# Gates' softmax chain kept in its PSUM bank, a work plan on another table of durations, and a preference for the array form TensorE is in

**Profile.** The page is one execution under the profiler, slowest core; times in us unless marked ns, Lnnn a source line. Parts: engine busy times, 40 slices in busy tenths (PEclk is TensorE's granted clock), DMA queues, the critical chain, the costliest instruction groups (busy, mean ns, idle before and its releaser), DMA issues.

```text
span 5005.2 us, 67480 instructions
## 1 busy us (share of the span) xinstructions
PE 4571.6 (91%) x21568; PEld 2352.4 (47%) x21568; DVE 3138.7 (63%) x3955; ACT 2516.0 (50%) x4577; POOL 3389.9 (68%) x2667
## 2 busy tenths in 40 slices
PE   4899999999999999998989989999999899899886
PEld 3455555545454545454444544544444445444333
DVE  4554545454545454576767777776767677777764
ACT  3343434353434343445656656556556566465453
POOL 1665656565656565566777778777778687777766
PEclk8999999999999999999999999999999999999988
DMA  7466565756555656554344344353434353443432
GB/s 227 123 175 176 154 189 154 202 154 179 143 166 145 174 144 164 145 141 133 96 120 125 98 128 131 87 148 112 131 104 121 102 142 91 126 123 96 126 87 72
DMA packets 516174, 682.50 MB, mean 136 GB/s; under 512 B 42609, under 2 KB 371825, under 8 KB 506609
## 3 DMA queue, kind: packets, MB, share of 16 engines
q1 hardware_dynamic: 515824, 678.18, 48.9%
HBM read 323.83 MB, written 150.99 MB: 95 GB/s over the span
## 4 chain that ended last, share of the span: by engine, by line
PE 73%; DVE 10%; DMA 7%; issue 4%; ACT 4%; SPq 2%; POOL 1%; ACTq 0%; DVEq 0%; POOLq 0%
PE aux L903 25%; PE aux L995 19%; PE aux L1009 17%; PE aux L977 6%; DVE nm L1333 3%; PE aux L1021 3%; DVE h_raw L1353 2%; DMA xs<-x_after_xattn 2%; ACT probs L1193 1%; SPq L792 1%; DMA xs<-in_x 1%; DMA x_after_xattn<-xs 1%; PE aux L947 1%; DMA raw<-in_ctxT 1%; PE aux L1029 1%
## 5 line engine op out<-in xcount | busy, mean ns | idle before, releaser
L882 POOL TENSOR_TENSOR added<-added,probs 128x512 f32<-128x512 f32 x1433 | 1828.5, 1307 | 904.2 <-PE aux L1009 517.3
L1333 DVE TENSOR_REDUCE nm<-aux 128x2 f32<-128x1024 f32 x1536 | 1809.9, 1220 | 908.4 <-PE aux L977 907.5
L1193 ACT ACTIVATE probs<-aux 128x512 f32<-128x512 f32 x2151 | 1186.5, 599 | 1086.8 <-PE aux L995 1047.3
L995 PE MATMUL aux<-stack 128*128 128x512 f32 x4096 | 1430.0, 441 | 145.9 <-ACT probs L1193 61.6
L995 PEld LDWEIGHTS aux<-stack 128*128 128x128 f32 x4096 | 721.3, 193 | 1003.3 <-issue 340.4
L1009 PE MATMUL aux<-probs,v 128*32 128x512 f32 (+1 forms) x4302 | 985.2, 628 | 2.4 <-ACT probs L1193 1.3
L882 POOL TENSOR_TENSOR added_f<-added_f,probs 128x512 f32<-128x512 f32 x537 | 679.5, 1301 | 124.3 <-PE aux L1009 104.3
L977 PE MATMUL aux<-ck_hi,cq_hi 32*128 32x512 f32 (+1 forms) x3072 | 466.8, 499 | 167.9 <-DVE nm L1333 133.9
L903 PE MATMUL aux<-xT_hi,wqk 128*128 128x512 f32 x1536 | 584.1, 424 | 3.7 <-ACT v_out L1163 1.6
L977 PEld LDWEIGHTS aux<-ck_hi,cq_hi 32*128 32x128 f32 (+1 forms) x3072 | 183.8, 191 | 631.9 <-issue 607.3
L903 PE MATMUL aux<-wvo,parts 128*128 128x512 f32 x1536 | 406.6, 402 | 13.4 <-issue 9.6
(11 more groups left out here) (128 smaller groups left out, 4535.1 us busy)
## 6 DMA issues: line engine op xcount, KB each, us to landing
wqk<-w_split SPq DMA_DIRECT2D x256, 256.0 KB, 3.8
wvo<-w_split SPq DMA_DIRECT2D x64, 1024.0 KB, 7.2
parts<-h_kept SPq DMA_DIRECT2D x128, 512.0 KB, 4.2
stack<-cq_hi SPq DMA_DIRECT2D x128, 256.0 KB, 6.0
stack<-ck_hi SPq DMA_DIRECT2D x128, 256.0 KB, 6.4
v_kept<-v_out SPq DMA_DIRECT2D x128, 256.0 KB, 2.5
v<-v_kept SPq DMA_DIRECT2D x64, 512.0 KB, 6.1
h_kept<-h_hi SPq DMA_DIRECT2D x128, 256.0 KB, 2.4
```

Of the source, the lines that this page charges most:

```text
L882: pool.tensor_tensor(onto, onto, exp_buffer(T, e), ALU.add).then_inc(added_ok, 1)
L995: ins = pe.matmul(out, stack[:, g % 2, e * ph.SLOTS + ks, jt * P:(jt + 1) * P], stack[:, g % 2, e * ph.SLOTS + qs, n * HALF:(n + 1) * HALF ...
L1193: act.activation(exp_buffer(T, e), aux[:, o.bank["S", T, e], :], ACT.Exp, scale=ph.SCALE).then_inc(probs_ok, 1)
L1333: dve.tensor_reduce(nm[:, half, first:first + 2 * TT - t:TT], aux[:, b:b + 2, :], axis=AX.X, op=ALU.max, negate=True).then_inc(emptied["dv ...
```

**Starting point.**

- time, median of 3 runs: 5000.62 us (4998.94 to 5014.54)
- span of the profiled execution: 5005.2 us
- TensorE matmul busy: 4571.6 us (91%)
- GpSimd busy: 3389.9 us (68%)
- VectorE busy: 3138.7 us (63%)
- ScalarE busy: 2516.0 us (50%)
- chain that ended last, by engine: PE 73%, DVE 10%, DMA 7%, issue 4%, ACT 4%
- idle before the maxima's products (L977): 167.9 us, of it 133.9 us until VectorE's reductions
- idle before the scores (L995): 145.9 us, of it 61.6 us until ScalarE's exponentials

**Task.**

```python
x = x + tanh(g_xattn[0]) * xattn(layernorm(x), ctx_768, Wq, Wk, Wv, Wo, bo)   # 8 heads of 64
x = x + tanh(g_ffn[0]) * ffn(layernorm(x), ...)                               # 16 heads of 32

def xattn(x, context, Wq, Wk, Wv, Wo, bo):
    q, k, v = x @ Wq, context @ Wk, context @ Wv        # split in 8 heads
    out = softmax(q @ k^T * SCALE) @ v
    return out @ Wo + bo

def ffn(x, ...):
    q, k, v = heads(Wq, bq), heads(Wk, bk), heads(Wv, bv)
    q = (q / norm(q) + query_embedding) * softplus(temperature)
    h = softmax(q @ k^T / sqrt(hd)) @ v                 # (N, 512) again
    gates = softmax(h @ Wr.T + br)                      # 15 routed heads, the top 3 are kept
    sw = softmax(h @ Ws.T + bs)                         # 2 columns
    s = 2 * sw[0] * sw[0] + 2 * sw[1] * 3 * (sum of the top 3 gates)
    return (h * s) @ Wp.T + bp
```

**Patch.**

`Plan.add` no longer takes a duration; the durations come from a table with two numbers for each kind of work: how long it holds its engine, and how long it takes until the others see it done. Entering and leaving the tiled forms of the array (`PV` and `sm` by columns, `mx` by rows, all else whole) has times of its own. When `run` picks the next ready piece for TensorE, each piece that isn't in the form the array is in has 0.8 added to its wished step. The wished steps themselves are those of before.

```diff
-AT = (dict(p=[2.5, 15.14, 35.81, 48.12], over=7.63, mx0=-7.37, ...
+AT = (dict(p=[2.5, 15.14, 35.81, 48.12], over=7.63, held=0.8, mx0=-7.37, ...
...
-    LAG = {"pe": 0.2, "act": 0.17, "dve": 0.15, "pool": 0.15, "sp": 2.5}
-    LANDING = {"cz": 4, "wr": 7, ..., "ol": 4, "vl": 4, "sd": 3}
-    TILING = {"PV": "columns", "sm": "columns", "mx": "rows"}
+    TILED = {"PV": "columns", "sm": "columns", "mx": "rows"}
+    TAKES = {"pe": {"S": (0.456, 0.66), "S/f": (0.228, 0.43), "PV": (1, 1.25), "mx": (0.662, 0.77), "mx/f": (0.435, 0.545), ...
+             "act": {..., "ex": (0.485, 0.6), ...}, "dve": {..., "mxr": (1.135, 1.22), ..., "gs": (0.9, 1.0), "gm": (2.6, 2.7)},
+             "pool": {"ad": (1.24, 1.29), ...}, "sp": {..., "sd": (6, 6.6), "sd/f": (6, 3.5), "md": (1, 1.7), ...}}
+    ISSUE, SIGNAL, REFILL, ENTER, LEAVE = 0.62, 0.09, 0.107, 0.09, 0.11
+    SHARED = ("hsl", "fl")
...
-                for it in sorted(line, key=lambda x: (step[x], str(x))):
+                wanted = lambda x: (step[x] + stage(batch(x)).AT["held"] * (name == "pe" and (x[0] in self.TILED) != (tiled is not None)), str(x))
+                for it in sorted(line, key=wanted):
...
-                        if held and it[0] not in ("S", "PV", "sm", "gt"):
+                        if held and events and it[0] not in ("S", "PV", "sm", "gt"):
...
                     if name == "pe":
-                        time += 0.1 * (self.TILING.get(it[0]) != tiling) + 0.1 * (free[name] < now)
-                        tiling = self.TILING.get(it[0])
+                        mode = self.TILED.get(it[0])
+                        if mode is None:
+                            begin += max(self.LEAVE * (tiled is not None), self.REFILL * (free[name] < now))
+                        elif tiled is None:
+                            begin += self.ENTER
+                        elif mode == tiled == "columns":
+                            begin -= 0.14
+                        tiled = mode
+                    elif it[0] in self.SHARED:
+                        begin = max(now, free["pool"])
```

```diff
-        if ph.ffn:
-            for half in range(2):
-                self.add(("gm", 2 * j + half), "dve", 4, b0 + (2 if half else -4), [...])
+                    if h // 2 % NG < NG - 1:
+                        self.add(("ga", h), "dve", b + 1.2, [("gt", h)])
+                    else:
+                        part = 2 * (h // HALVES) + h % 2
+                        self.add(("gs", part), "dve", b + 1.2, [("gt", h)])
+                        self.add(("ge", part), "act", b + 1.3, [("gs", part)])
+                        self.add(("gm", part), "dve", b + 1.4, [("ge", part), ("ope", TT * j - 1)])
...
-                        act.activation(gexp[:], glog[:, it[1] % 2], ACT.Exp).then_inc(gates_exp, 1)
+                        logits = aux[:, o.bank["gt", last_gates(it[1])], 0:TT // 2 * GC]
+                        act.activation(logits, logits, ACT.Exp).then_inc(gates_exp, 1)
...
-                        dve.tensor_tensor(nm[:, 0, 0:G * TT], nm[:, 0, 0:G * TT], nm[:, 1, 0:G * TT], ALU.min).then_inc(maxima_ok, 1)
+                        if g:
+                            wait_emptied(dve, ("mt", g - 1))
+                        dve.tensor_reduce(least[:, 0:G * TT], nm[:, :, 0:G * TT].rearrange("p h t -> p t h"), axis=AX.X, op=ALU.min).then_inc(maxima_ok, 1)
```

More of the change, by code:

```diff
@@ L149, in __init__, with add @@
         self.items, self.banks = self.run()
-    def add(self, item, engine, time, step, after=()):
+    def add(self, item, engine, step, after=()):
         assert item not in self.work, item
-        self.work[item] = (engine, time, after)
+        self.work[item] = (engine, after)
         self.step[item] = step + stage(batch(item)).AT["off"].get(item[0], 0)
@@ L161, in weights @@
             begun = ("pq", 0, 0, 0) if w == 2 else None
[L162 to L165, removed]
+            self.add(("wr", w), "sp", at, [("wlo", w - 1), begun])
+            self.add(("wh", w), "act", at, [("wr", w), ("ws", w - 2)])
+            self.add(("wlo", w), "dve", at, [("wh", w), ("wlo", w - 1)])
+            self.add(("ws", w), "sp", at, [("wlo", w)])
         for c in range(4 * NG):
             j, at = c // NG, c // NG * TURN + PHASES[0].AT["split"] + 3 * (c % NG)
[L168 to L175, removed]
+            self.add(("fr", c), "sp", at, [("fl", c - 2), ("tr", j + 1, 1, NG - 1)])
+            self.add(("fh", c), "act", at, [("fr", c), ("fs", c - 1)])
+            self.add(("fl", c), "dve", at, [("fh", c), ("fl", c - 1)])
+            self.add(("fs", c), "sp", at, [("fl", c)])
+        self.add(("ci", 0), "sp", -30)
+        self.add(("ca", 0), "dve", -20, [("ci", 0)])
+        self.add(("ce", 0), "act", -20, [("ca", 0)])
+        self.add(("cd", 0), "dve", -20, [("ce", 0)])
     def change(self):
@@ L197, in attend @@
                 after = [("S", *x) for x in before[-1:]] + [("ex", *x) for x in before[-AHEAD:1 - AHEAD] if len(before) >= AHEAD] + [("sd", T // STEPS, e), ("md", T // STEPS, e)]
-                self.add(("S", T, e), "pe", 0.23 * len(ph.score_passes()), T - 1 + 0.2 * e, after)
+                self.add(("S", T, e), "pe", T - 1 + 0.2 * e, after)
                 after = [("S", T, e)] + [("ex", *x) for x in before[-1:]]
@@ L208, in attend @@
                     after += [("sm", HALVES * B - 1), ("PV", TURN * B - 1)]
-                self.add(("ex", T, e), "act", 0.48, T - 1 + 0.2 * e, after)
+                self.add(("ex", T, e), "act", T - 1 + 0.2 * e, after)
                 if ph.is_added(T):
-                    self.add(("ad", T, e), "pool", 1.24, T + 0.2 * e, [("ex", T, e), ("ad", T, e - 1), ("ad", T - 1, e), ("PV", T - T % TT)])
+                    self.add(("ad", T, e), "pool", T + 0.2 * e, [("ex", T, e), ("ad", T, e - 1), ("ad", T - 1, e), ("PV", T - T % TT)])
@@ L227, in project @@
+                self.add(("hsl", h), "dve", b + 1.2, [("hs", h), ("gt", h)])
+                self.add(("hw", h), "sp", b + 1.5, [("hsl", h)])
     def project(self, g):
@@ L233, in project @@
         at, over = ph.AT["p"][(g + 2) % NG] + (g - 2) // NG * TURN, ph.AT["over"]
-        self.add(("wl", g), "sp", 2.4, at - 3, [("pk", g - 1, 1, last_g.chunks("pk") - 1), ("pq", g - 1, 1, NG - 1)] + [("ws", i) for i in range(2)] + [("fs", 4 * NG - 1)] * ph.ffn)
+        self.add(("wl", g), "sp", at - 3, [("pk", g - 1, 1, last_g.chunks("pk") - 1), ("pq", g - 1, 1, NG - 1)] + [("ws", i) for i in range(2)] + [("fs", 4 * NG - 1)] * ph.ffn)
         for i, (n, kind) in enumerate(((0, "pq"), (0, "pk"), (1, "pq"), (1, "pk"))):
@@ L238, in project @@
                 after = [(kind, g, n, c - 1)] if c else [("wl", g), ("sd", g - 1, last_head), source(kind, n)]
-                self.add((kind, g, n, c), "pe", 0.685, b + c * over / 4 / whole, after)
+                self.add((kind, g, n, c), "pe", b + c * over / 4 / whole, after)
             b += over / 4
@@ L242, in project @@
             if kind == "pk" or not ph.ffn:
-                self.add((kind + "a", g, n), "act", 0.57 if ph.ffn else 0.49, b, done + copied)
-                self.add((kind + "l", g, n), "dve", 0.63, b, [(kind + "a", g, n), (kind + "l", g, n - 1)])
+                self.add((kind + "a", g, n), "act", b, done + copied)
+                self.add((kind + "l", g, n), "dve", b, [(kind + "a", g, n), (kind + "l", g, n - 1)])
                 continue
@@ L248, in project @@
             before += [("vp", TT * B - 1, PHASES[0].KC - 1), ("pk", NG * B - 1, 1, PHASES[0].KC - 1)] if g == NG * B else []
[L249 to L254, removed]
+            self.add(("pqa", g, n), "act", b, done + before)
+            self.add(("ss", g, n), "pe", b + 0.1, [("pqa", g, n), ("fb", 0)])
+            self.add(("ssa", g, n), "act", b + 0.2, [("ss", g, n), earlier])
+            self.add(("s2", g, n), "dve", b + 0.3, [("ssa", g, n)])
+            self.add(("s3", g, n), "act", b + 0.4, [("s2", g, n), ("s3", g, n - 1)] + copied)
+            self.add(("s3p", g, n), "pool", b + 0.5, [("s3", g, n), ("s3p", g, n - 1)])
         last = "s3p" if ph.ffn else "pql"
@@ L258, in project @@
         for e in range(ph.G):
-            self.add(("sd", g, e), "sp", 0.63 * 6, max(at + over, before) + 0.1 * e, after + [("sd", g - 1, last_head), ("sd", g, e - 1)] + [("co", g - NG * B)])
+            self.add(("sd", g, e), "sp", max(at + over, before) + 0.1 * e, after + [("sd", g - 1, last_head), ("sd", g, e - 1)] + [("co", g - NG * B)])
     def maxima(self, g):
@@ L269, in maxima @@
             after = [(queries, g, n), ("pka", g, 0), ("pka", g, 1), ("mx", g, i - 1) if i else ("mt", g - 1)]
-            self.add(("mx", g, i), "pe", 0.44 if ph.ffn else 0.66, b, after)
+            self.add(("mx", g, i), "pe", b, after)
             for p in range(2):
-                self.add(("mxr", g, i, p), "dve", 1.14, b + 0.1 * p, [("mx", g, i)])
+                self.add(("mxr", g, i, p), "dve", b + 0.1 * p, [("mx", g, i)])
         b = step + ph.AT["mxn"]
```

(94 more changed lines are left out.)

91 lines of the change are left out of this document (46 added, 45 removed), and 8 rows, old and new, of the table TAKES.

**Effect.** Change in run time: -0.29%.

| | before | after |
|---|---|---|
| time, median of 13 runs | 5010.54 us (4998.94 to 5027.65) | 4994.37 us (4978.14 to 5007.41) |
| span of the profiled execution | 5005.2 us | 4976.4 us |
| TensorE matmul busy | 4571.6 us | 4439.2 us |
| chain that ended last | PE 73%, issue 4% | PE 67%, issue 13% |

The ratio after to before is 0.9971, 95% interval 0.9958 to 0.9983: 0.3% faster, where 1.3% was forecast (4935 us). TensorE is busy for 132 us less, and yet the span is only 29 us shorter.

What follows compares the result with a forecast made beforehand. TensorE was taken to bound the kernel; 5000 us less 45 (tiled-form visits), 20 (waits) and 0 (gates' chain) gave 4935 us, 8 times in 10 between 4860 and 5035 us.

Steps and rivals of the forecast that it cites:

- TensorE sets the time: Both phases: TensorE bounds the kernel, busy 1934 of 2000 us in the first and 2005 of 2200 in the second.
- What a lone visit to a tiled form costs: On TensorE, a maxima product between two whole-array products costs about 0.2 us for entering and leaving the tiled form.
- 200 to 250 entries would go: Second phase: the preference moves 200 to 250 lone maxima products, and some sums, next to a PV, saving 40 to 50 us.
- All on the path: On TensorE: the 40 to 50 us saved on tiled-form visits all shorten the kernel's time.
- Waits: TensorE waits 195 us in the second phase, 66 in the first; durations nearer the trace order away 20 us.
- The gates' chain: 16 pieces of a few us on VectorE, which has slack: a gain of 0 to 5 us.
- The way to slower: A late piece ahead of ready ones in each of 16 batches adds 130 us: 5085 us; slower by over 0.3%: 0.18.

**Why the prediction was wrong.**

The forecast was 4935 us, and the kernel takes 4994 us (0.3% less than before, ratio 0.9971). The main cause is the preference: it was forecast to bring 45 us and costs 140, because the order that it makes lets TensorE stand still longer than it saves work. With the preference alone taken out of the kernel after, the time is 4853 us. The gain that is left comes from the other two parts: the kernel before with the new durations, and the rest of the change without chain and preference, takes 4953 us, 50 less than before, and the gates' chain in PSUM brings another 100. So three effects of 50 to 140 us nearly cancel. Below, a stretch of slow clock is one in which the granted clock is 0.50, and its loss is half of TensorE's busy time there.

- **TensorE sets the time.** Right: it is busy for 89% of the span after, and no other engine for more than 68%.
- **What a lone visit to a tiled form costs, about 0.2 us.** Right. Three pairs of kernels that differ in the preference alone give it. TensorE's work (its busy time less the loss by slow clock) falls by 110 us for 538 entries to the tiled forms fewer on the new durations, by 88 us for 432 on the old ones, and by 110 us for 538 where VectorE's subtraction `h_raw - h_hi` is exchanged for a fill with zeros: 0.204 to 0.205 us each. The Trainium skill says the same in "TensorEngine Tiling (Array Packing)", Key Properties: changing the tiling mode drains the engine. The trace agrees, with this 0.2 us.
- **200 to 250 entries would go, worth 40 to 50 us.** Too few, and of the wrong kind: 514 went (1403 to 889), worth 105 us. Lone maxima products of the second phase fell only from 249 to 139. What went in the main are visits by one product with V alone, 558 before and 133 after in both phases, and the forecast did not count those. The first phase was written off, since its maxima products stood beside a product with V already, which is so for 213 of 256; but 253 of its 512 entries between 200 and 2000 us were a lone product with V, and the entries there fell to 243, as two such products now share one visit, mostly with a maxima product between them.
- **"All on the path".** This is the step that failed. TensorE's work fell by 110 us through the preference, its idle time rose by 188 us, and slow clock took 60 us more: 188 + 60 - 110 = 138 us, the difference of the spans 4976.4 and 4838.2. The preference picks, for TensorE alone, what comes next; the other four queues follow in the order that results, and there two things go wrong. In the second phase VectorE's subtraction `h_raw - h_hi`, with both inputs in SBUF, falls where GpSimd has a backlog of additions, and stands until the backlog is gone or nearly so: 21 times more than 2.5 us, 13.5 us and less until the last batch, with TensorE idle for up to 11 us. With that subtraction exchanged for the fill, which took 0.485 us each time, the kernel takes 4797 us instead of 4994. The same exchange is worth 116 us without the preference, so some 80 of the preference's 140 us come by this way. The other 60 us stay with the fill on both sides (4797 against 4737 us). Most of them are lost in the first phase, in waits of about 4 us for transfers that ScalarE's and TensorE's queues meet too early: with the fill, 80 us of idle time and 34 us of slow clock between 300 and 2100 us, against 8.5 and 0 without the preference. In the second phase, between 2600 and 4700 us, the idle time is alike (122 and 119 us) and slow clock costs 52 against 25 us. A batch is 5 us longer in the first phase and 2.5 in the second, and 8 of each are the 60 us.
- **Waits: 20 us of gain, since the wished steps were set for other durations.** Too small: they bring 50 us. They also bring them in one phase only: a batch of the first phase is 13 us shorter (262.9 to 249.8 us), where the kernel before had one or two stops of 3.1 to 4.5 us in each, and a batch of the second is 7 us longer, and the start 23 us.
- **The gates' chain: 0 to 5 us, since VectorE has slack.** The second step that failed: with the old chain put back into the kernel after without the preference, the time is 4953 us instead of 4853, so 100 us for the 0 to 5. VectorE's share of busy time (63%) said nothing about it. The chain lasted 9.3 to 12.3 us in the kernel before, where the plan held 4, and for that time the maxima's reductions stood behind it, with four banks of PSUM each. The waits of 5.5 and 6.5 us for "DVE nm" (the maxima's reduction), one of each in most batches, stood in the trace of before and were put down to the order in general.
- **The way to slower: one more stall of 4.5 us and its half clock in each batch.** The kind was right, and with the preference alone on the old durations the kernel is slower (5062 us, ratio 1.0125). The price was not: a stall on the subtraction is up to 11 us before the last batch. The sum was off as well, since it took the 4 us at half speed as lost whole; with half of them lost, 16 times 4.5 and 2 us are 104 us and not 130.

The Trainium skill has the contention in "SBUF — State Buffer", Who interferes with whom: "A DVE instruction with two SBUF inputs contends with a GpSimd instruction that reads SBUF". The traces agree: in the kernels with the subtraction, each one that overlapped a GpSimd instruction and took over 0.8 us ended about 0.55 us after the end of one, and the fill, which reads nothing, always takes 0.485 us.

What stays open is why the preference places the subtraction in the backlog. It is not the only source of long ones: without it 12 last over 2.5 us, with the old chain put back as well 9, and in the kernel before 4. The new plan takes the subtraction to start when the addition that runs is over (`SHARED` in the diff), so it never sees it wait for a row of them, and a plan that does was not tried. Nor was the preference tried with steps set anew, or with a smaller weight than 0.8.

**What to carry to other kernels.**

A rule that saves time on the busiest engine reorders every other queue, so look first at what those queues will meet: split its effect into work, idle time and clock, and do not read busy time alone. When a releaser is a short instruction, read what stood before it in its queue: here the reduction was named and a subtraction that waited for GpSimd was meant. On a chain of small instructions, take the durations from the trace one by one; here an instruction on 128x8 numbers that took 1.2 us was one that waited, and took 0.17 us where it did not.

**What the hardware showed that was not expected.**

- A VectorE instruction with two inputs in SBUF can be held back by one GpSimd instruction or by a whole row of them. The subtraction at 3160 us sat through 11 additions that followed each other without a gap, and ended 0.55 us after the last. Of the 128 subtractions of the kernel after, 77 waited for the end of one GpSimd instruction only, and 67 of these got in between two that followed each other without a gap. In the last batch of the kernel before one sat through 29 of them (35.4 us). Of the 21 long ones of the kernel after, 14 ended when GpSimd had nothing to do for the next 3 us or more; at 3173 us it had nothing to do because TensorE, which stood behind the subtraction, fed it no more. What lets one in at the next boundary and not another was not settled.
- Slow clock adds a fifth to a third to the price of the stalls here, by these traces: without the preference and with the fill, TensorE's busy time at a granted clock of 0.50 (1.2 of 2.4 GHz) is 103 us in all, half of which is lost beside an idle time of 265 us; in the kernel after it is 270 us, and half of it, 135 us, is lost beside the idle time of 537 us; in the kernel before it is 149 us beside 434. After a wait of 4.22 us at 1048.84 us four products took 1.91 us instead of 1.08.
